# Half-block prologue four halves deep, and a last block whose row tiles finish one after the other

### What is the reference?

```python
Qn = cos_normalize(x @ Wq.T); Kn = cos_normalize(x @ Wk.T)    # rows divided by max(norm, 1e-4)
att = softmax(where(adj > 0, Kn @ Qn.T, -9e15), axis=1)
prop = att @ x
has = (sum(adj, axis=1) > 0)[:, None]
prop = has * prop + (1 - has) * x
out = layernorm(x + 0.5 * prop + 0.5 * x)                      # over the 256 features, eps 1e-5
```

### Which lines change?

In the first block the projections run four halves ahead instead of three, the odd halves 1, 3 and 5 use the first two banks of `acc` (free until the first weighted sum) instead of half 1 using a scores bank, the projection of a step moves between the two halves of that step's weighted sum, and the weights are loaded from ScalarE's queue. The first weighted sum waits for the split of half 5. In the last block the low part of x is added in the same 256 columns as the high part (three 256-column matmuls in the place of a 512 and a 256), VectorE reads the sums from PSUM, ScalarE multiplies x, and the last three steps run tile by tile, so that row tiles 0 and 1 end first, then 2, then 3; the layer norm and the stores go in two pairs of tiles, the stores from two queues.

```diff
     TURN = 8
     LAG = 3
-    AHEAD = 3
+    AHEAD = 4
     EB = 4
...
         def qk_p(h):
-            return sc[:, 0, 0, :] if h == 1 else qk_bank
+            return acc[:, 0, :] if h in (1, 3, 5) else qk_bank
         def qk_t(h):
-            return sc[:, 0, 1, :] if h == 1 else tr_bank
+            return acc[:, 1, :] if h in (1, 3, 5) else tr_bank
+        def bank_users(h):
+            return h - 1 if h <= AHEAD + 2 else h
...
                 eng.wait_ge(s, value)
+        def store_last(eng, g, quads):
+            eng.wait_ge(y_done, TB * (BLOCKS - 1) + 2 * g + 2)
+            for q in quads:
+                eng.dma_start(out_tiles[BLOCKS - 1, q][:, 2 * D * g:2 * D * (g + 1)],
+                              y[LANES * q:LANES * (q + 1), 2 * g:2 * g + 2, :].rearrange("p t d -> p (t d)"))\
+                   .then_inc(last_stored, 16)
         @block.sync
...
             load_xt_half(0, 0, xt_head)
-            for a, w in enumerate((w_t_q, w_t_k)):
-                sp.dma_start(w_t[:, :, H * a:H * (a + 1)], w.rearrange("(h p) n -> p h n", h=DH)).then_inc(w_loaded, 16)
             load_xt_half(0, 1, xt_loaded[0])
             load_xt(1)
             load_adj(0, 0, 0)
+            load_x(xs[0], 0, xs_loaded[0])
             sp.wait_ge(projected, 2)
             load_xt(2)
-            load_x(xs[0], 0, xs_loaded[0])
+            load_adj(0, 1, 1)
+            sp.wait_ge(projected, 4)
+            load_xt(3)
+            sp.wait_ge(adj_packed, CHUNK_STEPS)
+            load_adj(0, 2, 0)
             load_x(xs[1], 1, xs_loaded[1])
-            load_adj(0, 1, 1)
...
                         sp.wait_ge(split_lo, 2 * b + 2)
                         sp.dma_start(k_store[b], k_split[b % 2]).then_inc(k_stored[b % 2], 16)
-                    if b + 3 < BLOCKS:
+                    if 0 < b and b + 3 < BLOCKS:
                         sp.wait_ge(projected, 2 * (b + 1) + 2)
...
                         sp.wait_ge(x_lo, 2 * (b - 2) + 2)
                         load_x(xs[b % 2], b, xs_loaded[b % 2])
-                if n == 0:
-                    sp.wait_ge(adj_packed, CHUNK_STEPS)
-                    load_adj(0, 2, 0)
                 if n % CHUNK_STEPS == CHUNK_STEPS - 1 and n < STEPS - 1:
...
             with_loop(sp, 2, BLOCKS - 1, 1, later_block)
             later_block(BLOCKS - 1, 0, False)
-            sp.wait_ge(y_done, TB * BLOCKS)
-            store_block(BLOCKS - 1)
-            sp.wait_ge(y_free, LOAD * (BLOCKS + 1))
+            for g in range(2):
+                store_last(sp, g, (0, 1))
+            sp.wait_ge(y_free, LOAD * BLOCKS)
+            sp.wait_ge(last_stored, 2 * LOAD)
...
                 pool.wait_ge(fin, FIN * (i + 1))
                 nc.gpsimd.tensor_tensor(rstd[:], var_e[:], minus_half[:], ALU.pow).then_inc(rstd_ready, 1)
-            with_loop(pool, 0, BLOCKS, 1, rows_std)
+            with_loop(pool, 0, BLOCKS - 1, 1, rows_std)
+            for g in range(2):
+                two = slice(2 * g, 2 * g + 2)
+                pool.wait_ge(last_var, g + 1)
+                nc.gpsimd.tensor_tensor(rstd[:, two], var_e[:, two], minus_half[:, two], ALU.pow).then_inc(last_rstd, 1)
...
                     nc.scalar.copy(acc_s[:, t, :], acc[:, t, :]).then_inc(acc_copied, 1)
-            for h in range(2):
-                square(h)
+            for a, w in enumerate((w_t_q, w_t_k)):
+                act.dma_start(w_t[:, :, H * a:H * (a + 1)], w.rearrange("(h p) n -> p h n", h=DH)).then_inc(w_loaded, 16)
+            square(0)
+            square(1)
+            split(0)
+            square(2)
+            split(1)
             act.wait_ge(adj_loaded[0], LOAD)
-            for h in range(2):
-                split(h)
-            square(2)
             pack(0, 0, 0)
+            square(3)
             pack(0, 0, 1)
             for n in range(STEPS):
-                if 2 <= n + 1 < STEPS:
-                    split(n + 1)
+                if n + 2 < STEPS:
+                    split(n + 2)
                 exps(n, n)
                 if n > 0:
                     high(n - 1, (n - 1) % EB)
-                if n + AHEAD < STEPS:
-                    square(n + AHEAD)
                 c = n // CHUNK_STEPS + 1
                 if n % CHUNK_STEPS == 0:
                     act.wait_ge(adj_loaded[c % 2], LOAD * (c // 2 + 1))
                 pack(CHUNK_STEPS * c, c % 2, n % CHUNK_STEPS)
+                if n + AHEAD < STEPS:
+                    square(n + AHEAD)
                 x_high(n)
...
             turns(act, turn, last_apart=True)
             high(TOTAL - 1, (TOTAL - 1) % EB)
-            copy_acc(BLOCKS - 1)
+            act.wait_ge(x_loaded, LOAD * BLOCKS)
+            act.wait_ge(y_free, LOAD * BLOCKS)
+            for t in range(TB):
+                act.wait_ge(last_x, t + 1)
+                nc.scalar.mul(y[:, t, :], x_row[:, t, :], x_fac[:, t:t + 1]).then_inc(last_x_done, 1)
+            for g in range(2):
+                store_last(act, g, (2, 3))
...
             normalise(1)
             split(0)
+            sum_squares(2)
+            normalise(2)
             split(1)
-            sum_squares(2)
+            sum_squares(3)
             transpose_mask(0, 0)
             for n in range(STEPS):
+                if n + 3 < STEPS:
+                    normalise(n + 3)
                 if n + 2 < STEPS:
-                    normalise(n + 2)
-                if 2 <= n + 1 < STEPS:
-                    split(n + 1)
+                    split(n + 2)
                 n_c = n // CHUNK_STEPS * CHUNK_STEPS
...
             turns(dve, turn, last_apart=True)
             low(TOTAL - 1, (TOTAL - 1) % EB)
-            row_factors(BLOCKS - 1)
-            row_x(BLOCKS - 1)
-            row_prop(BLOCKS - 1)
-            row_stats(BLOCKS - 1)
-            row_moments(BLOCKS - 1)
+            done = 0
+            def counted(instruction):
+                nonlocal done
+                done += 1
+                return instruction.then_inc(last_fin, 1)
+            def last_factors(t0, t1):
+                ts = slice(t0, t1)
+                dve.wait_ge(last_sums, t1)
+                sums = acc[:, ts, DF]
+                counted(nc.vector.tensor_scalar(half_m[:, ts], sums, 0.0, 0.5, ALU.is_gt, ALU.mult))
+                counted(nc.vector.tensor_scalar(r_max[:, ts], sums, 1e-30, None, ALU.max))
+                dve.wait_ge(last_fin, done)
+                nc.vector.tensor_scalar(x_fac[:, ts], half_m[:, ts], -1.0, 2.0, ALU.mult, ALU.add).then_inc(last_x, t1 - t0)
+                counted(nc.vector.reciprocal(r_inv[:, ts], r_max[:, ts]))
+                dve.wait_ge(last_fin, done)
+                counted(nc.vector.tensor_tensor(r_half[:, ts], r_inv[:, ts], half_m[:, ts], ALU.mult))
+            def last_prop(t):
+                dve.wait_ge(last_fin, done)
+                dve.wait_ge(last_x_done, t + 1)
+                counted(nc.vector.scalar_tensor_tensor(y[:, t, 0:DF], acc[:, t, 0:DF], r_half[:, t:t + 1], y[:, t, 0:DF],
+                                                       ALU.mult, ALU.add))
+            def last_stats(t, prop):
+                dve.wait_ge(last_fin, prop)
+                counted(nc.vector.bn_stats(stats[:, t, :], y[:, t, :]))
+            def last_moments(t0, t1):
+                ts = slice(t0, t1)
+                dve.wait_ge(last_fin, done)
+                counted(nc.vector.tensor_tensor(mean[:, ts], stats[:, ts, 1], stats[:, ts, 4], ALU.add))
...
+                nc.vector.tensor_tensor(var_e[:, ts], var_mean[:, ts], diff_sq[:, ts], ALU.add).then_inc(last_var, 1)
+            def last_norm(t):
+                dve.wait_ge(last_fin, done)
+                dve.wait_ge(last_rstd, t // 2 + 1)
+                nc.vector.tensor_scalar(y[:, t, :], y[:, t, :], mean[:, t:t + 1], rstd[:, t:t + 1],
+                                        ALU.subtract, ALU.mult).then_inc(y_done, 1)
+            last_factors(0, 2)
+            for t in range(2):
+                last_prop(t)
+            props = done
+            last_factors(2, 3)
+            for t in range(2):
+                last_stats(t, props)
+            last_moments(0, 2)
+            last_prop(2)
+            props = done
+            last_factors(3, 4)
+            last_stats(2, props)
+            last_prop(3)
+            last_stats(3, done)
+            last_moments(2, 4)
             for t in range(TB):
-                row_norm(BLOCKS - 1, t)
+                last_norm(t)
...
                 else:
                     pe.wait_ge(xt_loaded[b % 2], 16 * (b // 2 + 1))
-                if h == 2:
-                    pe.wait_ge(normed, 1)
-                elif h > 2:
-                    pe.wait_ge(normed, h)
+                if h >= 2:
+                    pe.wait_ge(normed, bank_users(h))
                 for j in range(STEP):
...
                     pe.wait_ge(ident_set, 2)
                 pe.wait_ge(normed, h + 1)
-                if h == 2:
-                    pe.wait_ge(split_lo, 1)
```

(87 more changed lines are left out.)

### What does the profiler show before the change?

How to read it: one execution, slowest core, us unless ns; L and a number is a source line. 1 busy time by engine, 2 the same in 40 slices (tenths; PEclk the granted TensorE clock), 3 DMA queues, 4 the chain that set the end, 5 groups by cost and what they waited for, 6 DMA issues and landing times.

```text
span 2106.0 us, 38194 instructions
## 1 busy us (share of the span) xinstructions
PE 2075.4 (99%) x11904; PEld 1190.5 (57%) x11904; DVE 1552.4 (74%) x1903; ACT 1576.7 (75%) x1727; POOL 131.8 (6%) x122
## 2 busy tenths in 40 slices
PE   6999999999999999999999999999999999999997
PEld 4777655555555555555555555555555555555554
DVE  5777867768686777867768686776868677686865
ACT  5777777777777777777777777777777777777774
POOL 3545100000000000000000000000000000000000
PEclk9999999999999999999999999999999999999999
DMA  7777776767667676766757666676766767676672
GB/s 184 191 189 178 163 146 137 157 131 164 137 132 156 138 163 132 156 137 139 157 127 164 139 153 136 134 164 133 157 133 144 155 131 157 139 161 132 132 159 50
DMA packets 557205, 310.14 MB, mean 147 GB/s; under 512 B 20208, under 2 KB 545520, under 8 KB 557168
## 3 DMA queue, kind: packets, MB, share of 16 engines
q1 hardware_dynamic: 557168, 309.67, 67.4%
HBM read 297.53 MB, written 12.06 MB: 147 GB/s over the span
## 4 chain that ended last, share of the span: by engine, by line
issue 90%; PE 8%; DVE 1%; POOL 0%; ACT 0%; DMA 0%; SPq 0%; POOLq 0%; DVEq 0%; ACTq 0%
PE acc L574 3%; PE acc L621 1%; PE acc L617 1%; PE acc L619 1%; PE acc L588 1%; PE sc L603 1%; PE sc L602 1%; PE sc L601 1%; POOL rn L268 0%; DVE ex L433 0%; DVE ss L400 0%; ACT packed L323 0%; DMA w_t<-w_t_k 0%; DVE acc_s L408 0%; DVE pl L439 0%
## 5 line engine op out<-in xcount | busy, mean ns | idle before, releaser
L640 PE MATMUL acc<-xc,ph 128*128 (+1 forms) x3840 | 1273.8, 379 | 0.0
L641 PE MATMUL acc<-xc,pl 128*128 (+1 forms) x3840 | 1046.7, 273 | 0.0
L433 DVE SCALAR_TENSOR_TENSOR ex<-mask,ex 128x1024 f32<-128x1024 int8 x512 | 629.3, 1229 | 497.0 <-ACT ex L334 495.4
L334 ACT ACTIVATE ex<-sc 128x1024 f32<-128x1024 f32 x512 | 525.0, 1025 | 462.0 <-PE sc L603 461.2
L640 PEld LDWEIGHTS acc<-xc,ph 128*128 128x128 f16 x3840 | 375.7, 98 | 453.6 <-ACT acc_s L351 2.0
L439 DVE TENSOR_TENSOR pl<-ex,ph 128x1024 f16<-128x1024 f32 x512 | 623.6, 1218 | 0.3 <-ACT ph L329 0.3
L323 ACT ACTIVATE packed<-raw 128x1024 int8<-128x1024 int32 x512 | 542.4, 1060 | 0.0
L329 ACT CAST ph<-ex 128x1024 f16<-128x1024 f32 x512 | 531.7, 1038 | 0.7 <-PE acc L641 0.7
L641 PEld LDWEIGHTS acc<-xc,pl 128*128 128x128 f16 x3840 | 375.8, 98 | 93.8
L601 PE MATMUL sc<-kk,qh 128*128 (+1 forms) x1024 | 388.4, 379 | 0.0
L602 PE MATMUL sc<-kk,qh 128*128 (+1 forms) x1024 | 388.3, 379 | 0.0
(11 more groups left out here) (62 smaller groups left out, 527.4 us busy)
## 6 DMA issues: line engine op xcount, KB each, us to landing
raw<-adj SPq DMA_DIRECT2D x1024, 256.0 KB, 4.5
x_row<-x SPq DMA_DIRECT2D x96, 128.0 KB, 3.7
out<-y SPq DMA_DIRECT2D x64, 128.0 KB, 3.9
xt<-x_t SPq DMA_DIRECT2D x15, 512.0 KB, 5.7
y<-x SPq DMA_DIRECT2D x32, 128.0 KB, 2.7
k_split<-acc_s SPq DMA_DIRECT2D x14, 256.0 KB, 5.2
kk<-k_split SPq DMA_DIRECT2D x14, 256.0 KB, 4.2
xt<-x_t SPq DMA_DIRECT2D x2, 256.0 KB, 4.4
```

The costliest lines, as they stand in the source:

```text
L334: nc.scalar.activation(ex[:, s % EB, :], sc[:, (s + 1) % 2].rearrange("p a n -> p (a n)"), ACT.Exp, scale=1.0 / SCALE ** 2).then_inc(exp_d ...
L433: nc.vector.scalar_tensor_tensor(both, mask[:, slot, :, STEP * pair:STEP * (pair + 1)].rearrange("p n a -> p a n"), 0.0, both, ALU.is_gt, ...
L640: nc.tensor.matmul(acc[:, t, :], ph[:, slot, cols], x_both, start=(first and u == 0), stop=False)
L641: last = nc.tensor.matmul(acc[:, t, 0:D], pl[:, slot, cols], x_hi_u, start=False, stop=(last_step and u == STEP - 1))
```

### How fast was the old version?

| what | value |
|---|---|
| device time, median of 3 runs | 2107.57 us (2106.67 to 2108.96) |
| the profiled execution: time, span | 2107.81 us, 2106.0 us |
| busy: PE, ACT, DVE, POOL | 2075.4, 1576.7, 1552.4, 131.8 us |
| PE busy in 0-10, 10-20, 20-30, 30-50 us | 4.99, 6.22, 5.45, 16.63 us |
| granted TensorE clock in the same four | 1.00, 0.83, 1.00, 0.91 |
| PE busy in 50-90 and in 200-400 us | 40.00 of 40, 200.00 of 200 us |
| chain that ended last, by line: L574 (projection) | 2.8% of the span |

### What was expected?

The prediction took TensorE to bound the kernel, without a gap from 50 to 2092 us. Its terms summed as 2107.6 - 3.5 (prologue) - 5.2 (end) + 0.6 (256-column matmuls) = 2099.5 us, range 2094.5 to 2103.5 us.

### Faster or slower?

The edit hardly moved the run time (-0.28%).

The changed kernel takes 2103.1 us (median of 9 runs, 2100.81 to 2105.16) against 2109.18 us before (9 runs, 2106.67 to 2110.96): ratio 0.9972, interval 0.9962 to 0.9982, so 6.1 us or 0.3% faster. The second time (in the experiments) it took 2102.46 us against 2109.65 us, 7.2 us faster. The profiled execution took 2104.55 us with a span of 2102.8 us. It is 3.2 us shorter than the profiled span of before, less than the medians say; the experiments show why (the first 50 us differ from execution to execution).

The account below looks back on a forecast made before the run.

Parts of the forecast that it names:

- The end of the program: After TensorE's last instruction: the stretch to the end of the span shrinks from 13.9 to 8.7 us, 5.2 us less.
- Three 256-column matmuls for a pair: In the last block: three 256-column matmuls take some 0.02 us a step more than a pair, 0.6 us in 32 steps.
- The prologue: In the first 50 us: projections further ahead and weights on their own queue give 3.5 us, not all of the waits.
- one projection and one transposition done in gaps: At the start: 1.97 + 0.60 = 2.6 us of TensorE work moves into gaps from the later full stretch.
- the strongest way to no gain: Wait for half 5 and fuller VectorE steps delay the first weighted sum 6.2 us, leaving about 2108 us; within 0.2%: 0.10.
- Moving the projection changes nothing where TensorE is full: In TensorE's full stretch: putting the projection between the halves of a weighted sum changes nothing.
- The weights from a second queue: At the start, where projections wait 5.0 us for the weights: their own queue gives about 1 us.

### Why was the prediction right in direction, and which terms were off?

The forecast was 2099.5 us, a gain of 8.1 us from 2107.6 us, with a range of 2094.5 to 2103.5 us. Measured were 2103.1 us, a gain of 6.1 us, and 7.2 us the second time. The first of these times lies only 0.4 us within the range: 1.6 us of the difference from the forecast are the kernel before, which took 2109.18 us beside the change instead of the 2107.6 us that the sum starts from, and 2.0 us are a smaller gain.

- **The end of the program (forecast 5.2 us less): right, and the main cause of the gain.** With the new last block alone, on the old prologue, the kernel took 2103.94 instead of 2109.42 us, 5.5 us less. The profiles show it the same way: from TensorE's last instruction to the end of the span 13.9 us became 8.4 us. Two row tiles have their products and statistics by the time TensorE is done, so that only those of the last tiles and the norms are left behind it, and the addition of halves (1.2 us) is gone. The parts of the new end (the order by tiles, the sums read from PSUM, the product on ScalarE, the stores from two queues) weren't run one by one, so how much each gives is open.
- **Three 256-column matmuls for a pair (forecast 0.6 us more): right.** From the last scores of the first block to TensorE's end it took 0.7 us longer with the new last block alone. The matmuls of 256 columns start 0.109 us apart, those of 512 columns 0.216 us, so the pair takes 0.325 us. The Trainium skill's page "TensorE: Matmul & The Clock Gate", section "Back-to-back issue gap", gives N/2.4 + 2.5 ns from one isolated matmul of N columns to the next; by its 2.5 ns, 256 triples would cost 256 x 2.5 ns = 0.64 us more (an estimate from that page), and the trace agrees. For a stream with weight loads the same section gives about 131 ns at 512 columns; this stream, at 0.216 us, does not show that.
- **The prologue (forecast 3.5 us less): the term that was mis-sized.** With the new prologue alone the kernel took 2107.57 instead of 2109.42 us, 1.85 us less (ratio 0.9982 to 1.0001). The forecast added up one projection and one transposition done in gaps (2.6 us) and the weights (1 us). The first is there: from the scores of step 28 to those of step 31, the stretch that loses them, it took 12.2 us in all six profiles of the new prologue and 14.5 us in both of the old one, 2.3 us less. But the forecast did not follow what the work ahead waits for, and the start gives part of it back. Two things do that:
  - *The second chunk of the adjacency.* The new prologue gets to the packing of this chunk at 20.6 to 21.9 us, 2 to 5 us earlier than the old one, before the chunk is there, and the change put the square of half 4 (the next half's row norms) behind the packing. ScalarE waited 5.8, 3.8 and 0.6 us for the chunk in three profiles of this prologue; the first weighted sum started 17.5 us after it each time, and the last scores of the first block at 211.8, 209.0 and 207.1 us; in two profiles of the old prologue it was 210.6 and 211.7 us. So the gain runs from about 4 us to a small loss, execution by execution, and the single pair of profiles (3.2 us shorter) understated the change. Putting the square back ahead of the packing wasn't tried.
  - *The split of half 5* (the low parts of q and k). The forecast named this wait as the strongest way to no gain, and put its price at a whole step, 6.2 us. The wait is real, 3.5 to 5.0 us ahead of the first weighted sum, but the price was too high: that sum started between 1.4 us later and 2.7 us earlier than the 42.7 us of the kernel before. VectorE had the split behind a normalisation that waits for GpSimd's power. Put ahead of that, the first weighted sum came 1.8 us earlier against that normalisation, and the kernel took 2099.05 us.

  With both undone (chunk asked for first, split ahead) the kernel took 2097.7 us, where the change as made took 2102.46 us beside it: 4.8 us of the prologue's gain were lost to these two orders and to the lower clock behind the gaps.
- **"Moving the projection changes nothing where TensorE is full": not borne out.** From the scores of step 4 to those of step 28, with the projection in every step, it took 150.3 us in both traces of the old order and 148.6 to 149.1 us in all six of the new one, 1.2 to 1.8 us less. The difference lies at the projection: in the old order it starts about 0.07 us behind the end of the scores in one step and 0.16 us in the next, in the new order 0 to 0.08 us behind the first half of the weighted sum in nearly every step, and in the first steps it takes 1.73 instead of 1.80 us. With the 2.3 us above this makes 3.5 to 4.1 us; that the new prologue alone gained 1.85 us means that its start loses about 2 us (an estimate from these numbers). Without this gain, which was not forecast, the prologue would have given next to nothing, so that it came out within 2 us of its forecast is in part luck. The place of the projection and the greater distance ahead weren't tried one by one, so which of them does it is open.
- **The weights from a second queue (forecast about 1 us): mostly not there.** The first projection started at 5.01 and 4.85 us in the two profiles of the old prologue, and at 4.55 to 5.64 us in the six of the new one.

### What carries over to other kernels?

A software pipeline that is made deeper pays only as far as every engine's program order and the load order follow it: look for the operation that stands behind a foreign wait (here a split behind a power, a square behind a load) and put what is ready ahead of it. At the end of a program, order the last work by output tile instead of by step, so that the tail of all tiles but the last runs under the engine that ends last; here that, together with the other edits of the last block, gave 5.5 us. Where the first microseconds hang on transfers, one pair of profiles can mislead by several microseconds; read the same marker (here the scores of a certain step) in several of them.

### What did the runs show of the hardware?

- A gap can cost twice. After 5.0 us without work TensorE's 256-column matmuls started 0.21 us apart instead of 0.11 us (granted clock 0.50, the lower level of 1.2 GHz), and the projection behind them took 2.94 instead of 1.89 us; the stretch from the first weighted sum to the next scores took 7.03 us. Behind gaps of 3.2 to 4.8 us in four other profiles it took 6.05 to 6.46 us, and behind one of 1.8 us 4.79 us at a granted clock of 1.00.
- The issue of a transfer can itself be held up by those ahead of it: the four issues of the first block of x took 1.82 us on SyncE's queue in the kernel before and 5.27 us in the kernel after, where they came straight behind those of the adjacency's first chunk. Where the adjacency's second chunk was asked for there instead, the four took 1.83 and 1.82 us again, and the eight issues of the two chunks 10.0 and 9.1 us. Before, and then after:

```profile
10.83 1.82 SPq L163 DMA_DIRECT2D x_row<-x  x4
```

```profile
5.53 5.27 SPq L180 DMA_DIRECT2D x_row<-x  x4
```

- The same program got the same chunk of data at 26.5 us in one execution and at 24.4 us in another, with DMA shares of 1.14 to 1.18 of the engines in the 10 to 30 us stretch of both (the packets' times as a share of the 16 engines' time, which can pass 1).
